# Next block's third and fourth z chunk transposed and split one projection earlier in an audio tower kernel

**Profiler page.** One profiled execution on the slowest core, in us unless ns is written; L12 is line 12 of the kernel. 1 busy time (PEld: TensorE's weight loads), 2 busy tenths in 40 slices (PEclk: granted clock), 3 DMA queues, 4 the chain that ended last, 5 costly groups with the idle time before them and its releaser, 6 DMA issues. The chain is left out here.

```text
span 1510.8 us, 29746 instructions
## 1 busy us (share of the span) xinstructions
PE 1362.7 (90%) x11154; PEld 1089.8 (72%) x11155; DVE 753.9 (50%) x1619; ACT 499.8 (33%) x810; POOL 504.9 (33%) x658
## 2 busy tenths in 40 slices
PE   0567999899999999999999999999999845999997
PEld 0346777778787878878787878878787634778876
DVE  0431627273736455463737455463736355655554
ACT  0423342434343433434343433434343330111111
POOL 0313132313324141414224141414323023566554
PEclk9978999999999999999999999999999967999999
DMA  1502111111112020202112020202102352444443
GB/s 28 163 21 42 40 37 45 33 42 39 48 33 60 20 58 23 55 35 46 44 36 60 21 58 24 56 35 46 44 20 50 83 169 77 156 149 152 157 148 103
DMA packets 48261, 96.58 MB, mean 64 GB/s; under 512 B 10262, under 2 KB 10646, under 8 KB 48226
## 3 DMA queue, kind: packets, MB, share of 16 engines
q1 hardware_dynamic: 33282, 60.27, 14.6%
q0 software_dynamic: 13872, 35.83, 7.6%
q10 hardware_dynamic: 1072, 0.00, 0.0%
HBM read 49.14 MB, written 35.78 MB: 56 GB/s over the span
## 5 line engine op out<-in xcount | busy, mean ns | idle before, releaser
L1082 PE MATMUL qk_out<-z_t_high,wqk_high 128*128 128x512 f32 (+1 forms) x640 | 267.1, 417 | 8.4 <-DVE z_t_low L768 7.4
L1082 PE MATMUL qk_out<-z_t_high,wqk_low 128*128 128x512 f32 (+1 forms) x640 | 256.2, 400 | 0.0
L1082 PE MATMUL qk_out<-z_t_low,wqk_high 128*128 128x512 f32 (+1 forms) x640 | 255.0, 398 | 0.0
L1082 PE MATMUL row_out<-w_ffn_halves,z_t_high 128*128 x568 | 183.7, 405 | 5.2 <-DVE z_t_low L1031 2.2
L1082 PEld LDWEIGHTS qk_out<-z_t_high,wqk_high 128*128 128x128 f32 (+1 forms) x640 | 119.6, 187 | 41.8 <-DVE z_t_low L768 13.9
L650 ACT ACTIVATE q_features<-qk_out,bias_scalar 64x512 f32<-64x512 f32 x128 | 87.5, 684 | 177.4 <-PE qk_out L1082 151.4
L1082 PEld LDWEIGHTS qk_out<-z_t_high,wqk_low 128*128 128x128 f32 (+1 forms) x640 | 118.8, 186 | 32.9
L752 DVE BATCH_NORM_STATS2 stat<-h 128x6 f32<-128x512 f32 x64 | 44.4, 694 | 192.2 <-ACT h L589 189.6
L1082 PEld LDWEIGHTS qk_out<-z_t_low,wqk_high 128*128 128x128 f32 (+1 forms) x640 | 119.9, 187 | 26.5 <-issue 0.3
L745 DVE TENSOR_TENSOR frames_t_low<-transposed,frames_t_high 128x512 fp32r<-128x512 f32 x64 | 43.9, 688 | 170.2 <-ACT frames_t_high L581 166.2
L855 DVE STREAM_TRANSPOSE prob_t<-prob 32x256 f32<-32x256 f32 x256 | 111.5, 435 | 27.6 <-POOL prob L504 24.5
(11 more groups left out here) (163 smaller groups left out, 2714.5 us busy)
## 6 DMA issues: line engine op xcount, KB each, us to landing
h_rows<-h SPq DMA_DIRECT2D x64, 257.0 KB, 3.1
samples<-in_x SPq DMA_DIRECT2D x64, 248.0 KB
w_ffn_halves<-in_L_ffn_W SPq DMA_DIRECT2D x8, 1024.0 KB, 8.7
q_features<-v SPq DMA_DIRECT2D x65, 96.0 KB
k_features<-v SPq DMA_DIRECT2D x65, 96.0 KB
gathered<-h_rows,index_now POOLq DMA_INDIRECT x71, 3.4
out<-result,index_now POOLq DMA_INDIRECT x71, 2.9
raw_wq_wk<-in_L_attn_wq SPq DMA_DIRECT2D x1, 1024.0 KB, 8.7
```

What stands on the lines that cost most here:

```text
L1082: last = pe.matmul(out_ap, w, m, start=n == 1, stop=n == 3 * len(pairs))
```

**Starting point.**

| | before |
|---|---|
| measured time, median of 3 | 1498.62 us |
| span of the profiled execution | 1510.8 us |
| TensorE matmuls busy | 1362.7 us (90%) |
| TensorE weight loads busy | 1089.8 us (72%) |
| VectorE busy | 753.9 us (50%) |
| ScalarE busy | 499.8 us (33%) |
| GpSimd busy | 504.9 us (33%) |

**Reference program.**

```python
h = einsum('bfh,kh->bfk', frames, D)                 # DCT
# attention, on x = layernorm(layernorm(h)) * g + b
q_s, k_s, v_s = x @ wq + bq, x @ wk + bk, x @ wv + bv    # 8 heads of 64
q_p, k_p = x @ wqp + bqp, x @ wkp + bkp                  # 8 heads of 12 point values
logits = q_s @ k_s.T * d**-0.5 - |q_p - k_p|**2 * pscale
h = h + (softmax(logits) @ v_s) @ wo + bo
# experts, on y = layernorm(h)
mem = sum(y[..., 0:1] > BINS)
h = h + y @ W[mem]
```

**Modification.** Only the order of work in three of the programs is changed. On TensorE, the transposes of z chunk 2 stand right behind `project(i, 0)`, and those of chunk 3 right behind `project(i, 1)`. On ScalarE, the high part of chunk 2 stands ahead of that of attention tile 2, and the high part of chunk 3 ahead of that of attention tile 3. On VectorE, the low part of chunk 2 comes ahead of that of attention tile 2, and the low part of chunk 3 with that of attention tile 3 ahead of `h1_tile(i, 1)`.

```diff
--- before.py
+++ after.py
@@ -698,7 +698,7 @@
                     act.activation(ot_h[:, t % 2, :, :], tr[t % 2][:, :], ACT.Copy).then_inc(ot_high, 1)
                     if t == 0:
                         exponent(i, T - 1)
-                    for cc in ((), (0, 1), (2,), (3,))[t]:
+                    for cc in ((), (0, 1, 2), (3,), ())[t]:
                         if nxt:
                             z_high(i + 1, cc, False)
 
@@ -949,17 +949,16 @@
                 if nxt:
                     z_low(i + 1, 0)
                     z_low(i + 1, 1)
+                    z_low(i + 1, 2)
                 attended_low(i, 2)
                 h1_tile(i, 0, first)
+                if nxt:
+                    z_low(i + 1, 3)
+                attended_low(i, 3)
                 h1_tile(i, 1, first)
                 channel0(i, 0)
-                if nxt:
-                    z_low(i + 1, 2)
-                attended_low(i, 3)
                 h1_tile(i, 2, first)
                 channel0(i, 1)
-                if nxt:
-                    z_low(i + 1, 3)
                 h1_tile(i, 3, first)
                 channel0(i, 2)
                 channel0(i, 3)
@@ -1291,14 +1290,14 @@
                     transpose_z(i + 1, 0)
                     transpose_z(i + 1, 1)
                 project(i, 0)
+                if nxt:
+                    transpose_z(i + 1, 2)
                 attend(i, 2)
                 project(i, 1)
                 if nxt:
-                    transpose_z(i + 1, 2)
+                    transpose_z(i + 1, 3)
                 attend(i, 3)
                 project(i, 2)
-                if nxt:
-                    transpose_z(i + 1, 3)
                 project(i, 3)
 
             body(0, True, True, False)
```

**Estimate beforehand.** TensorE was taken to set the pace. A block gets 2.3 - 0.1 - 0.66 = 1.5 us longer, 15 blocks 23 us: 1522 us, between 1511 and 1533.

**Outcome.** New time over old: 1.0333, so slower.

The changed kernel takes 1549.38 us (median of 4 runs, 1545.50 to 1551.49), against 1499.46 us for the kernel before on the same chip: a ratio of 1.0333, with a 95% interval of 1.0314 to 1.0352. That is 50 us slower, where 23 us were forecast.

The account below looks back on a forecast made before the run.

Parts of the forecast that it names:

- Direction: Whole kernel: slower, since TensorE sets the pace and waits for chunk 0's buffer; slower 0.93, within 0.3% 0.04, faster 0.03.
- Length of the pause: Ahead of the third attention product: chunk 2's transpose waits for VectorE's low part of chunk 0, stopping TensorE 2.3 us.
- The third attention product's own wait for probabilities: On TensorE, at the third attention product: its wait of about 0.1 us a block goes.
- The pause repeats in each block: In 15 blocks: VectorE's lag repeats, since its work hangs on TensorE's first attention products; 1.5 us a block, 23 us.
- Price of the pause: On TensorE, ahead of the third attention product: the stop costs its own length, 2.3 us a block.
- Removed waits: At the next block's first feature product: waits for chunk 3's low part go, 9.9 us in all, 0.66 a block.
- Late stores and ranking: First two h1 tiles run later on VectorE, so a store lands later and ranking may wait; possible extra, no size.

**Why the prediction was wrong in its size.**

The change made the kernel 3.3% slower (1499.5 to 1549.4 us). The main cause is a new wait: the transpose of z chunk 2 stands ahead of the third attention product and writes the PSUM buffer of chunk 0, which VectorE reads only behind 3.6 us of probability transposes. TensorE stops 15 times for 2.3 us. Behind 12 of these pauses its granted clock falls from 1.00 to 0.50 for 3.4 us. With VectorE's low part of chunk 0 moved ahead of the probability transposes, and nothing else touched, pause and fall were gone and the kernel was 0.8% faster than the one before (1505.6 us against 1517.4 on a second chip, ratio 0.9922). With the part of the change that concerns the third chunk (index 2) alone it took 1558.0 us there. The full change took 1560.1 us on a third chip, where the kernel before took 1518.1.

- **Direction: right.** The forecast said slower, since TensorE paces the loop and would wait for the buffer of chunk 0.
- **Length of the pause: right.** 2.3 us were forecast from the lag of VectorE in the trace before, 2.28 us measured. In one block the transpose starts 609.26 - 606.58 = 2.68 us after the last projection matmul, 2.45 more than the usual 0.23 from one such matmul to the next. The times agree: the kernel with the pause filled by matmuls took 36.3 us more than the one without the pause (1542.0 and 1505.6 us), 2.42 us a block.
- **The third attention product's own wait for probabilities: gone, as forecast.** Weight loads waited there 8.9 us in 17 times before and 3.4 us in 2 after. It was put at 0.1 us a block.
- **The pause repeats in each block: right.** 34.2 us in 15 waits.
- **Price of the pause: this step failed.** It was priced at its own length, with TensorE at full clock behind it, and the sum had no term for the clock. What followed was 3.4 us at the clock 0.50: the next attention product took 1.98 us and not 1.09. This is the larger part of the 27 us that were missing. With ten unread matmuls in the pause, which took 2.43 us and kept the clock at 1.00, the kernel took 1542.0 us, against 1560.1 us with the pause empty: 18 us for the falls alone. (These two were timed on different chips; the kernel before differs by 0.7 us between them.) By the first trace of the changed kernel, 12 falls of 3.4 us at half speed are about 20 us. The Trainium skill, "TensorE: Matmul & The Clock Gate", section "Terms", puts the penalty of time below the full clock at that time multiplied by (1 - K/N), where K/N is the granted clock, here one half. By that rule the estimate is the same 20 us, and the 18 us measured agree. The trace of the kernel before already held such a case, which the forecast did not use: the features once waited 2.64 us, and the matmuls behind that wait ran at half clock, 0.42 us apart and not 0.23.
- **Removed waits: right in kind, near in size.** 9.9 us were forecast for the wait at the block's end, where the next block's features wait for the low part of chunk 3. Of one wait of 0.57 us 0.29 were taken as lost; the rest is 0.28 and not 0.27 as put, which makes the total 9.7. With the part that concerns the fourth chunk (index 3) alone a block took 67.5 us, where the first trace of the kernel before has 68.0: 0.5 us a block, 8 us in 15. It was timed on the second chip and gained 13 us there (1517.4 to 1504.3). A trace of the kernel before on the third chip, where it takes about the same time, has longer waits at the block's end than the first trace (TensorE's matmuls 11.9 us against 7.4), which may be why.
- **Late stores and ranking: hardly there.** They were named as a possible extra. The wait of the matmul that ranks the rows for their experts is 7.4 us in 2 waits, against 6.4 us in 1. VectorE's waits for stores of rows are 30.5 us, against 26.1.

The sum, by what was measured: 15 x (2.45 - 0.1 - 0.5) = 28 us for pauses less removed waits, and 18 us for the falls, make 46 us; 50 were measured, and 4 are not assigned. On the other two chips the kernels give the parts by themselves: without the pause 11.8 us less than the kernel before, 36.3 us for the pause, 18.2 us for the falls, 42.7 us in all, and 42.1 were measured. The blocks say it too: 68.0 us before, 71.6 us after, 70.1 us with the pause filled, 67.6 us without it.

The rival theory, that late work on VectorE made up the rest, fell: the kernel without the pause keeps the changed order of the h1 tiles (projection added to the rows) on VectorE and is faster than the one before.

**What to carry to other kernels.**

Before work is moved ahead on one engine, look up who last reads the buffer that it writes, and when that reader comes to it: here, on the two slower chips, the change cost 2.7%, and with the reader of chunk 0 moved as well it gained 0.8%. In a kernel like this, whose TensorE is otherwise always busy, a new pause of 2 to 3 us is to be priced with a possible stretch at half clock behind it, here about 1.5 us for each fall on top of 2.4. The profile page's row of clock digits is too coarse to show it; one matmul group's length without and behind the pause (1.09 and 1.98 us) shows it at once. Waits of that length that stand in the trace before the change are worth a look first: what the clock did there is a hint of what a new one may cost.

**What the runs showed of the hardware.**

The granted clock fell behind a pause of 2.3 us in an engine that was otherwise busy (from 1.00 to 0.50, for 3.4 us), though not each time. In the changed kernel's trace the first two pauses, 2.2 us long with the same work around them, brought no fall:

```profile
249.78 0.63 PE L1104 MATMUL qk_out<-small,z 128*128 128x128 f32 x4 [2.24 <-DVE z_t_low L768]
250.33 1.09 PE L1209 MATMUL transposed<-prob_t,v 128*64 128x128 f32 x16
```

The next 12 did, and the last did not. In a second execution of the same kernel some pauses in the middle had none either, such as this one of the same 2.3 us:

```profile
404.50 0.63 PE L1104 MATMUL qk_out<-small,z 128*128 128x128 f32 x4 [2.31 <-DVE z_t_low L768]
405.05 1.09 PE L1209 MATMUL transposed<-prob_t,v 128*64 128x128 f32 x16
```

What decides between the two was not tested. In both executions 12 of 15 pauses had a fall. The kernel before shows falls too, early in its loop, at a wait of 2.64 us of the features (the matmuls behind it start 0.42 to 0.54 us apart and not 0.23) and at one of 3.87 us of the scores:

```profile
260.57 0.74 PE L1082 MATMUL qk_out<-z_t_high,wqk_high 128*96 128x512 f32 x1 [2.64 <-DVE z_t_low L768]
261.11 0.63 PE L1082 MATMUL qk_out<-z_t_low,wqk_high 128*96 128x512 f32 x1
261.53 0.63 PE L1082 MATMUL qk_out<-z_t_high,wqk_low 128*96 128x512 f32 x1
...
295.71 0.96 PE L1192 MATMUL scores<-k_features,q_features 128*32 128x32 f32 x50 [3.87 <-issue]
296.60 0.80 PE L1082 MATMUL qk_out<-z_t_high,wqk_high 128*128 128x512 f32 x1
```

A wait of 3.09 us in the same trace had none: the granted clock reads 1.00 up to 215 us. So the length of the idle time alone does not decide.

```profile
210.76 0.75 PE L1192 MATMUL scores<-k_features,q_features 128*32 128x32 f32 x64 [3.09 <-DMA k_features<-v]
```

Only the two levels 1.00 and 0.50 stand in the clock records of all traces. The Trainium skill, "TensorE: Matmul & The Clock Gate", section "What's actually happening", names two states, idle at 1.2 GHz and busy at 2.4 GHz. The traces agree on the two levels; the lower one came here after 2.3 us of idle time and lasted for 3.4 us in which TensorE was busy again.

The kernel before took 1499.5 us on one chip and 1517 to 1518 us on two others. Matmuls of features wait 4.5 us longer for the low part of chunk 3 in the trace from one of the slower chips (11.9 us against 7.4), which is a part of that; the rest was not followed up.
